# Layer-0 attention with V in column quarters, routing one round deeper, and the clips on GpSimd

## The chip, the cores and the metric

The kernel runs on one core of a Trainium2 chip. The metric is the device time of one execution in microseconds (us), as the median of several runs. The core has a matmul engine (TensorE, here PE; its weight loads are PEld), VectorE (DVE), ScalarE (ACT), GpSimd (POOL) and SyncE (SP), which issues transfers. The engines run their own instruction lists in order and wait for one another on semaphores.

## The reference, cut to what matters

Eight batches of 256 tokens with 256 features go through two layers. The changed code computes layer 0's cross attention and the routing that follows it:

```python
q = hs @ Wq.T + bq; k = at @ Wk.T + bk; v = at @ Wv.T + bv      # 16 heads of 16, 64 context keys
scores = clip(q @ k.T / 4, -50, 50)                             # masked keys: -50
probs = softmax(scores)
ctx = probs @ v                                                 # per head
delta = layernorm(rs * (ctx @ Wo.T + bo)) * gamma + beta
x = x + delta
logits = layernorm(x) @ gate.T; top 8 of 48 kept experts, at most 96 tokens each
```

The routing turns the top 8 of each token into an expert and a place in that expert's list. The expert FFN of layer 0 gathers the rows by these lists, and layer 1 follows; neither is changed.

## The kernel before, in words

Layer 0's attention and routing run as a software pipeline of rounds. In round b, stage 0 works on batch b (statistics of x, normalised `hs`, its transpose, the query), stage 1 on batch b-1 (scores, exponentials, clips, PV, out projection, `delta`), stage 2 on b-2 (x1, `h_rows`, its transpose, router logits, top 8, selection, counts and positions), stage 3 on b-3 (keys of the places, the one-hot tables), stage 4 on b-4 (the slot matmuls). Rounds 5 to 7 are one hardware loop on each engine, the others are written out. In each engine's `body` the order of calls is written by hand and is the order of execution; there is no planner.

The two heads of a pair lie side by side: k_blk and v_blk hold, for each pair of heads r, the even head on partitions 0 to 63 (its 64 keys) and the odd head on 64 to 127. Scores come out with keys on partitions, [128 keys of two heads] x [256 tokens], four groups j of two pairs m. Group j reads rows 32 j to 32 j + 31 of k_blk and the query. ACT takes the exponential of each group (`b_exp`, L633) into `prob`, DVE clips it between two bounds (`b_clip`, L1325), which also applies the mask. PV (`b_pv`, L902) takes `prob` of a pair as the weights, [128 keys] x [128 tokens], and streams 34 columns: 17 for each head, 16 of V and a column of ones that gives the softmax denominator. DVE divides (`b_att`, L1333 and L1335), PE transposes (`b_T`, L911), ACT copies (`b_attT`, L662), PE projects (`b_o`, L918), DVE adds the bias and takes statistics (`b_delta`, L1341). POOL computes the powers of the variances (L437, L463, L465), the masked keys (L448) and x + beta (L454). The logits are L935, the top 8 L1384 to L1391, the counts L946 to L949, the positions L966 and L967, the slots L977.

## Time and profile before

| what | us |
|---|---|
| median of 3 runs | 724.06 |
| lowest and highest | 716.65 and 731.24 |
| the profiled execution | 725.49 |
| its span | 723.7 |
| PE busy in the span | 589.3 (81%) |
| DVE busy | 425.6 (59%) |
| POOL busy | 264.3 (37%) |
| ACT busy | 180.8 (25%) |

The span is the time from the first to the last instruction of the profiled execution; its own time is 1.8 us more. A busy share is an average over parts that have different limits: attention and routing of layer 0 end at 241 us, the expert stage of layer 0 follows until about 440 us, then layer 1. The page also gives the clock that TensorE was granted, in tenths of 2.4 GHz. A timeline merges neighbouring instructions of one line: start, time from the first start to the last end, engine, line, operation, and in brackets how long the engine had stood idle and who released it.

### The profile page before, as it was taken

What the parts mean: (1) busy time and instruction counts of PE and PEld (TensorE: products, weight loads), DVE (VectorE), ACT (ScalarE), POOL (GpSimd) and SP (SyncE); (2) the same over time, 40 slices, a digit from 0 to 9 for tenths busy, and PEclk for the clock granted to TensorE, in tenths of its full rate; (3) what the DMA queues carried; (4) which work ended last, traced back from release to release, by engine and by line L of the source; (5) the groups of instructions that cost most, each with busy time, mean ns of one, the idle gap of its engine ahead of it and who ended that gap; (6) DMA issues with size and microseconds to landing.
All of it is one profiled execution on the core that took longest, in us unless ns stands there. A gap on an engine that the chain in (4) does not pass through costs nothing.

```text
span 723.7 us, 11315 instructions
## 1 busy us (share of the span) xinstructions
PE 589.3 (81%) x3480; PEld 495.7 (68%) x3480; DVE 425.6 (59%) x1271; ACT 180.8 (25%) x391; POOL 264.3 (37%) x323
## 2 busy tenths in 40 slices
PE   4878999999994794765752286999999999999995
PEld 2666988888783573654641154788888879797985
DVE  4455786677766431121228354678777777868574
ACT  1122223222221021111110030424242424243330
POOL 5122221222301476777777431232232323231222
PEclk9866656656665797577786575899999999999998
DMA  5288011000001377567644440000000000000000
GB/s 180 76 264 268 11 33 33 5 27 32 15 18 33 114 205 194 134 154 185 130 66 44 112 128 4 0 2 15 1 16 1 14 0 14 14 2 16 1 16 14
DMA packets 34575, 46.93 MB, mean 65 GB/s; under 512 B 6830, under 2 KB 28342, under 8 KB 34534
## 3 DMA queue, kind: packets, MB, share of 16 engines
q1 hardware_dynamic: 24998, 35.47, 15.5%
q0 software_dynamic: 7680, 10.33, 8.4%
q10 hardware_dynamic: 1856, 0.63, 0.3%
q8 instruction: 21, 0.34, 0.2%
q14 instruction: 20, 0.16, 0.1%
HBM read 32.47 MB, written 13.92 MB: 64 GB/s over the span
## 4 chain that ended last, share of the span: by engine, by line
PE 35%; DMA 12%; issue 10%; POOL 6%; DVE 4%; ACT 1%; POOLq 0%; SPq 0%; DVEq 0%; ACTq 0%
PE bank L91 6%; PE bank L93 5%; PE bank L92 5%; PE bank L1146 4%; PE bank L1168 3%; DMA sum_scratch<-y_a,give 3%; DMA sum_scratch<-x_all,give 3%; DMA sum_scratch<-y_b,give 3%; PE bank L1186 2%; POOL act_low L579 2%; POOL sum_scratch L527 2%; PE bank L1148 1%; PE bank L1080 1%; DMA late<-sum_scratch 1%; PE bank L1161 1%
## 5 line engine op out<-in xcount | busy, mean ns | idle before, releaser
L579 POOL TENSOR_TENSOR act_low<-act,act_high 128x256 fp32r<-128x256 f32 x64 | 47.0, 735 | 113.9 <-DVE act_high L1772 113.9
L91 PE MATMUL bank<-hT,gu_all_cut 128*128 128x256 f32 x256 | 75.7, 296 | 0.0
L92 PE MATMUL bank<-hT_low,gu_all_cut 128*128 128x256 f32 x256 | 72.7, 284 | 0.0
L93 PE MATMUL bank<-hT,late_cut 128*128 128x256 f32 x192 | 54.6, 284 | 0.0
L902 PEld LDWEIGHTS bank<-early,prob 128*128 128x128 f32 x256 | 52.2, 315 | 1.5 <-DVE early L1487 1.5
L902 PE MATMUL bank<-early,prob 128*128 128x34 f32 (+1 forms) x256 | 52.2, 387 | 1.1 <-DVE early L1487 1.1
L802 ACT ACTIVATE silu<-bank 128x256 f32<-128x256 f32 x64 | 23.9, 384 | 116.8 <-PE bank L93 116.8
L91 PEld LDWEIGHTS bank<-hT,gu_all_cut 128*128 128x128 f32 x256 | 49.2, 192 | 2.2 <-issue 2.0
L1784 DVE SCALAR_TENSOR_TENSOR delta<-bank,share_c,delta 128x256 f32<-128x256 f32 x112 | 48.8, 477 | 1.7 <-PE bank L93 1.1
L92 PEld LDWEIGHTS bank<-hT_low,gu_all_cut 128*128 128x128 f32 x256 | 49.3, 193 | 0.2
L1768 DVE TENSOR_TENSOR act<-silu,bank 128x256 f32<-128x256 f32 x64 | 26.8, 419 | 35.9 <-ACT silu L802 35.3
L91 PE MATMUL bank<-down_all_cut,act_high 128*128 128x256 f32 x128 | 40.1, 313 | 6.2 <-POOL act_low L579 5.3
L1080 PE MATMUL bank<-xbT,late 128*96 128x96 f32 x256 | 33.8, 312 | 7.3 <-DVE xbT L1613 6.6
L1146 PE MATMUL bank<-k_blk,qT 128*128 128x512 f32 x64 | 38.3, 684 | 1.6 <-POOL k_blk L565 1.5
L1080 PEld LDWEIGHTS bank<-xbT,late 128*96 128x96 f32 x256 | 32.4, 225 | 9.2 <-issue 4.3
L93 PEld LDWEIGHTS bank<-hT,late_cut 128*128 128x128 f32 x192 | 37.4, 195 | 0.0
L565 POOL TENSOR_TENSOR k_blk<-kT,cst 128x512 f32<-128x512 f32 x16 | 16.4, 1049 | 54.5 <-PE bank L1148 54.5
L93 PE MATMUL bank<-down_all_cut,act_low 128*128 128x256 f32 x128 | 36.2, 283 | 0.0
L1634 DVE TENSOR_TENSOR act<-silu,bank 96x192 f32<-96x192 f32 x24 | 8.4, 350 | 46.5 <-ACT silu L731 46.5
L1613 DVE COPY xbT<-bank 128x384 f32<-128x384 f32 x12 | 6.7, 558 | 48.3 <-PE bank L1067 48.3
L776 ACT ACTIVATE prob<-prob 128x512 f32<-128x512 f32 x32 | 20.2, 631 | 50.5 <-DVE prob L1681 50.5
L1168 PE MATMUL bank<-v_blk,cdup 128*128 128x34 f32 (+1 forms) x256 | 31.7, 281 | 0.9 <-DVE att L1691 0.9
(237 smaller groups left out, 1453.0 us busy)
## 6 DMA issues: line engine op xcount, KB each, us to landing
late<-in_gu SPq DMA_DIRECT2D x8, 768.0 KB, 4.9
late<-in_down SPq DMA_DIRECT2D x8, 384.0 KB, 5.0
x_all<-in_gu SPq DMA_DIRECT2D x4, 768.0 KB, 5.6
sum_scratch<-zrow SPq DMA_DIRECT2D x18, 128.0 KB, 1.9
x_all<-in_x SPq DMA_DIRECT2D x8, 256.0 KB, 2.9
gu_all<-in_gu SPq DMA_DIRECT2D x8, 256.0 KB, 7.9
sum_scratch<-x_all SPq DMA_DIRECT2D x8, 256.0 KB, 2.1
rows_scratch<-h_rows SPq DMA_DIRECT2D x8, 256.0 KB, 2.2
```

What stands on the lines that cost most here:

```text
L91: pe.matmul(out, left[0].bitcast(F32R), right[0].bitcast(F32R), start=start, stop=False)
L92: pe.matmul(out, left[0].bitcast(F32R), right[1].bitcast(F32R), start=False, stop=False)
L93: return pe.matmul(out, left[1].bitcast(F32R), right[0].bitcast(F32R), start=False, stop=stop)
L579: pool.tensor_tensor(act1_low[e % 2][:].bitcast(F32R), act1[e % 2][:], act1_high[e % 2][:], ALU.subtract)\
L776: act.activation(soft[:, u, :], soft[:, u, :], ACT.Exp).then_inc(S["soft_set"], 1)
L802: act.activation(silu1[e % 2][:], banks[5 + e % 2][:, 0:SEQ], ACT.Silu).then_inc(S["silu1_set"], 1)
L902: mm = pe.matmul(banks[PV_BANK[j]][:, 2 * VW * r:2 * VW * r + 2 * VW], prob[:, r % 4, r // 4, P * j:P * j + P], v_blk[0][:, b, r].rearrang ...
L1080: mm = pe.matmul(banks[2 + e // 2][0:INTER0, o:o + CAP], gu0[h][:, k, e, INTER0 * s:INTER0 * s + INTER0], xbT[:, k, CAP * e:CAP * e + CAP] ...
L1146: pe.matmul(o, qT[:, m, P * j:P * j + P], k1_blk[:, m].rearrange("p h c -> p (h c)"), start=True, stop=False)
L1168: mm = pe.matmul(banks[4][:, 2 * VW * r:2 * VW * r + 2 * VW], softT[:, 2 * j + r // 4, P * (r % 4):P * (r % 4) + P], v_blk[1][:, b, r].rea ...
L1768: dve.tensor_tensor(act1[e % 2][:], silu1[e % 2][:], banks[5 + e % 2][:, SEQ:2 * SEQ], ALU.mult)\
L1784: ins = dve.scalar_tensor_tensor(o_rows[:, j, :], banks[7][:, D * j:D * j + D], share_c[:, j, e:e + 1], before, ALU.mult, ALU.add)
```

## The change

PV now has V as its weights: for each of the four pairs g of a half m, `v_blk` [128 keys] x [32 features of two heads], with `prob` of that pair streaming, 256 tokens, into partitions 32 g to 32 g + 31 of bank 3. A second matmul of the same shape with a constant table of ones (four of its 32 columns used over both m) gives the denominators in bank 1. So PV leaves features on partitions, already transposed. ACT copies both out (`b_den`), PE transposes the denominators (`b_denT`), DVE takes reciprocals (`b_rden`), ACT repeats each over the 16 features of its head (`b_spread`), PE transposes that (`b_spread`), and DVE multiplies numerators by it (`b_att`). The old division, transposes of `att` and ones columns of `v_blk` of layer 0 go.

The clips move from DVE to POOL. Counts, weights and positions move from stage 2 (batch b-2) to stage 3 (batch b-3). The order of calls in all four bodies changes, and PE and POOL no longer loop over rounds 5 to 7 but have them written out. DVE's body now runs: weights (b-3), x1, counts (b-3), `h_rows`, statistics of x, keys, choice, `hs`, one-hot tables, `b_rden`, values, top 8 (b-2), `b_att`, selection, `delta`. That part of the diff, table sizes and the layer-1 lines, which only renumber semaphores, are left out here.

```diff
@@ -447,6 +453,12 @@
                     head = cst[:, C_HEAD2 + a:C_HEAD2 + a + 1, None].broadcast_to([P, KC, CTX])
                     pool.tensor_tensor(k_blk[:, :, a, :], src[:, :, b, :], head, ALU.mult).then_inc(S["k_set"], 1)
+            def b_clip(b, j):
+
+                at_least(pool, S["exp_set"], 4 * b + j + 1)
+                v = prob[:, j].rearrange("p m s -> p (m s)")
+                pool.tensor_scalar(v, v, hi[:, b:b + 1], lo[:, 0:1], ALU.min, ALU.max).then_inc(S["clip_set"], 1)
+
             def b_beta(b):
                 hold(pool, S["x1_set"], 2 * b)
...
@@ -468,8 +480,14 @@
                 rstd(b, S["mv_h_set"], mv_h, ve_h, S["ve_h_set"], rstd_h, S["rstd_h_set"])
             def body(b, stages=range(5)):
+                if 1 in stages:
+                    b_clip(b - 1, 0)
                 if 2 in stages:
                     b_rstd2(b - 2)
+                if 1 in stages:
+                    b_clip(b - 1, 1)
+                    b_clip(b - 1, 2)
+                    b_clip(b - 1, 3)
                 if 0 in stages:
                     a_rstd(b)
                     a_keys(b)
...
@@ -656,11 +675,20 @@
                     act.activation(etop[:, j, :], top[:, j, :], ACT.Exp, bias=ntop[:, j:j + 1],
                                    accum_out=den[:, j:j + 1]).then_inc(S["etop_set"], 1)
-            def b_attT(b):
-                at_least(act, S["att_T"], b + 1)
+            def b_den(b):
+                at_least(act, S["pv_mm"], 2 * b + 2)
+                at_least(act, S["den0_T"], b)
+                act.activation(den0[:], banks[1][:, 0:SEQ], ACT.Copy).then_inc(S["den0_set"], 1)
                 at_least(act, S["o_mm"], b)
-                act.activation(attT[:].rearrange("p k s -> p (k s)"), banks[5][:, :], ACT.Copy)\
-                    .then_inc(S["attT_set"], 1)
+                act.activation(attT[:].rearrange("p k s -> p (k s)"), banks[3][:, :], ACT.Copy)\
+                    .then_inc(S["num_set"], 1)
+
+            def b_spread(b):
+                at_least(act, S["rden0_set"], b + 1)
+                at_least(act, S["spread_mm"], b)
+                act.activation(spread[:].rearrange("p j m h d -> p (j m h) d"),
+                               rden0[:].rearrange("p j m h -> p (j m h)")[:, :, None]
+                               .broadcast_to([P, ST * HEADS, DH]), ACT.Copy).then_inc(S["spread_set"], 1)
             def c_wT(b):
                 at_least(act, S["countT_set"], b + 1)
...
@@ -681,23 +709,23 @@
                 if 1 in stages:
                     b_exp(b - 1, 0)
                     b_exp(b - 1, 1)
-                if 3 in stages:
-                    c_w(b - 3)
-                if 2 in stages:
-                    c_hT(b - 2)
-                if 1 in stages:
                     b_exp(b - 1, 2)
                     b_exp(b - 1, 3)
-                if 2 in stages:
-                    c_exp(b - 2)
-                if 1 in stages:
-                    b_attT(b - 1)
+                if 3 in stages:
+                    c_wT(b - 3)
+                    c_w(b - 3)
+                if 1 in stages:
+                    b_den(b - 1)
+                if 2 in stages:
+                    c_hT(b - 2)
                 if 0 in stages:
                     a_hsT(b)
-                if 2 in stages:
-                    c_wT(b - 2)
+                if 1 in stages:
+                    b_spread(b - 1)
                 if 0 in stages:
                     a_q(b)
+                if 2 in stages:
+                    c_exp(b - 2)
             act.wait_ge(S["bias_in"], 16 * 3)
             for b in range(0, 5):
...
@@ -891,25 +919,41 @@
                               k_blk[rows, m].rearrange("p a c -> p (a c)"), qT[rows, m, :],
                               start=True, stop=True).then_inc(S["s_mm"], 1)
-            def b_pv(b, j):
+            def b_pv(b):
                 at_least(pe, S["clip_set"], 4 * b + 4)
-                if j == 0:
-                    at_least(pe, S["att_set"], 2 * b - 1)
-                else:
-                    at_least(pe, S["w_set"], 2 * (b - 1))
-                for r in range(PAIRS):
-                    mm = pe.matmul(banks[PV_BANK[j]][:, 2 * VW * r:2 * VW * r + 2 * VW], prob[:, r % 4, r // 4, P * j:P * j + P],
-                                   v_blk[0][:, b, r].rearrange("p a d -> p (a d)"), start=True, stop=True)
-                mm.then_inc(S["pv_mm"], 1)
-
-            def b_T(b):
-                at_least(pe, S["att_set"], 2 * b + 2)
+                at_least(pe, S["num_set"], b)
+                at_least(pe, S["rden0_set"], b)
+                for m in range(KC):
+                    ones = cst[:, C_ONES + 32 * m:C_ONES + 32 * m + 32]
+                    for g in range(4):
+                        rows = slice(32 * g, 32 * g + 32)
+                        num = pe.matmul(banks[3][rows, SEQ * m:SEQ * m + SEQ],
+                                        v_blk[0][:, b, 4 * m + g].rearrange("p a d -> p (a d)"), prob[:, g, m, :],
+                                        start=True, stop=True)
+                    if m == KC - 1:
+                        num.then_inc(S["pv_mm"], 1)
+                    for g in range(4):
+                        rows = slice(32 * g, 32 * g + 32)
+                        den = pe.matmul(banks[1][rows, 0:SEQ], ones, prob[:, g, m, :], start=m == 0,
+                                        stop=m == KC - 1)
+                den.then_inc(S["pv_mm"], 1)
+
+            def b_denT(b):
+                at_least(pe, S["den0_set"], b + 1)
+                for j in range(ST):
+                    mm = pe.transpose(banks[1][:, SEQ + P * j:SEQ + P * j + P], den0[:, P * j:P * j + P], ident)
+                mm.then_inc(S["den0_T"], 1)
+
+            def b_spread(b):
+
+                at_least(pe, S["spread_set"], b + 1)
                 at_least(pe, S["delta_set"], b)
-                for j in range(ST):
-                    for k in range(KC):
-                        mm = pe.transpose(banks[5][:, SEQ * k + P * j:SEQ * k + P * j + P], att[:, j, P * k:P * k + P], ident)
-                mm.then_inc(S["att_T"], 1)
+                for m in range(KC):
+                    for j in range(ST):
+                        mm = pe.transpose(banks[5][:, SEQ * m + P * j:SEQ * m + P * j + P],
+                                          spread[:, j, m].rearrange("p h d -> p (h d)"), ident)
+                mm.then_inc(S["spread_mm"], 1)
             def b_o(b):
                 at_least(pe, S["attT_set"], b + 1)
...
@@ -982,46 +1024,48 @@
             def body(b, stages=range(5)):
                 first = isinstance(b, int) and b == 1
+                if 1 in stages:
+                    b_s(b - 1, 0)
+                    b_s(b - 1, 1)
+                if first:
+                    values(1)
+                if 3 in stages:
+                    c_count(b - 3)
                 if 4 in stages:
                     d_slots(b - 4, 0)
-                if 1 in stages:
-                    b_s(b - 1, 0)
-                    b_s(b - 1, 1)
-                    if first:
-                        values(1)
-                if 4 in stages:
-                    d_slots(b - 4, 1)
                 if 1 in stages:
                     b_s(b - 1, 2)
                 if first:
                     values(2)
+                if 3 in stages:
+                    c_wT(b - 3)
                 if 1 in stages:
                     b_s(b - 1, 3)
-                if 2 in stages:
-                    c_T(b - 2)
-                    c_l(b - 2)
                 if first:
                     values(3)
                     pe.wait_ge(S["v_set"], 8)
-                    pe.wait_ge(S["vblk_ones"], 4)
-                if 1 in stages:
-                    b_pv(b - 1, 0)
-                    b_pv(b - 1, 1)
-                if 2 in stages:
-                    c_count(b - 2)
-                if 1 in stages:
-                    b_T(b - 1)
+                if 4 in stages:
+                    d_slots(b - 4, 1)
+                if 3 in stages:
+                    c_pos(b - 3)
+                if 1 in stages:
+                    b_pv(b - 1)
+                if 2 in stages:
+                    c_T(b - 2)
                 if 0 in stages:
                     a_T(b)
-                if 2 in stages:
-                    c_wT(b - 2)
-                if 1 in stages:
-                    b_o(b - 1)
+                if 1 in stages:
+                    b_denT(b - 1)
                 if 0 in stages:
                     a_q(b, 0)
+                if 2 in stages:
+                    c_l(b - 2)
+                if 1 in stages:
+                    b_spread(b - 1)
+                if 0 in stages:
                     a_q(b, 1)
-                if 2 in stages:
-                    c_pos(b - 2)
+                if 1 in stages:
+                    b_o(b - 1)
             pe.wait_ge(S["cst_in"], 16)
             for b in range(0, 5):
...
@@ -1318,22 +1362,18 @@
                                             ALU.subtract, ALU.mult)
                 ins.then_inc(S["hs_set"], 1)
-            def b_clip(b, j):
-
-                at_least(dve, S["exp_set"], 4 * b + j + 1)
-                v = prob[:, j].rearrange("p m s -> p (m s)")
-                dve.tensor_scalar(v, v, hi[:, b:b + 1] if isinstance(b, int) else hi[:, bass.ds(b, 1)], lo[:, 0:1],
-                                  ALU.min, ALU.max).then_inc(S["clip_set"], 1)
-
-            def b_att(b, j):
-                at_least(dve, S["pv_mm"], 2 * b + j + 1)
-                at_least(dve, S["att_T"], b)
-                src = banks[PV_BANK[j]][:, 0:HEADS * VW].rearrange("p (h v) -> p h v", v=VW)
-                r = rden[:, j].rearrange("p r a -> p (r a)")
-                dve.reciprocal(r, src[:, :, DH]).then_inc(S["rden_set"], 1)
-                at_least(dve, S["rden_set"], 2 * b + j + 1)
-                dve.tensor_tensor(att[:, j, :].rearrange("p (h d) -> p h d", d=DH), src[:, :, 0:DH],
-                                  r[:, :, None].broadcast_to([P, HEADS, DH]), ALU.mult).then_inc(S["att_set"], 1)
+            def b_rden(b):
+                at_least(dve, S["den0_T"], b + 1)
+                at_least(dve, S["spread_set"], b)
+                src = banks[1][:, SEQ:2 * SEQ].rearrange("p (j g n) -> p j g n", j=ST, g=4)[:, :, :, 0:4]
+                dve.reciprocal(rden0[:].rearrange("p j m (g a) -> p j g m a", a=2),
+                               src.rearrange("p j g (m a) -> p j g m a", a=2)).then_inc(S["rden0_set"], 1)
+
+            def b_att(b):
+                at_least(dve, S["spread_mm"], b + 1)
+                at_least(dve, S["num_set"], b + 1)
+                v = attT[:].rearrange("p k s -> p (k s)")
+                dve.tensor_tensor(v, v, banks[5][:, :], ALU.mult).then_inc(S["attT_set"], 1)
             def b_delta(b):
                 at_least(dve, S["o_mm"], b + 1)
```

The first place is PE's list in a round in the middle of the rounds, before the change:

```order
L977 MATMUL bank<-xb_a,y_b 96x96 x8
L890 MATMUL bank<-qT,k_blk 128x256 x4
...
L928 MATMUL bank<-cst,h_rows 128x128 x4
L935 MATMUL bank<-gate,hT 128x128 x4
L902 MATMUL bank<-early,prob 128x34 x16
...
L911 MATMUL bank<-cst,att 128x128 x4
L871 MATMUL bank<-cst,hs 128x128 x4
L955 MATMUL bank<-cst,wsel 128x128 x2
L918 MATMUL bank<-wo,attT 128x256 x4
L877 MATMUL bank<-hsT,wq 128x256 x4
```

The same round after the change, from the scores on (L931 are V's quarters, L938 the ones, L945 the denominators, L954 the spread reciprocals, L905 the query, L962 the out projection):

```order
L999 MATMUL bank<-cst,wsel 128x128 x2
...
L931 MATMUL bank<-prob,early 32x256 x4
L938 MATMUL bank<-prob,cst 32x256 x4
...
L972 MATMUL bank<-cst,h_rows 128x128 x4
L899 MATMUL bank<-cst,hs 128x128 x4
L945 MATMUL bank<-cst,den 128x128 x2
L905 MATMUL bank<-hsT,wq 128x256 x2
L979 MATMUL bank<-gate,hT 128x128 x4
L954 MATMUL bank<-cst,spread 128x128 x4
...
L962 MATMUL bank<-wo,attT 128x256 x4
```

PV now stands ahead of the `h_rows` transposes and the logits, the query is in two halves around logits and spread, and the out projection ends the round, with the next round's scores right behind it.

The second place is POOL's list of a round, before:

```order
L435 TENSOR_SCALAR ve_h<-mv_h 128x2
L437 TENSOR_TENSOR rstd_h<-ve_h,half 128x2
L435 TENSOR_SCALAR ve_a<-mv_a 128x2
L437 TENSOR_TENSOR rstd_a<-ve_a,half 128x2
L448 TENSOR_TENSOR k_blk<-early,cst 128x2x64 x2
L454 TENSOR_TENSOR xbeta<-x_all,beta 128x256 x2
```

and after the change:

```order
L460 TENSOR_SCALAR prob<-prob,hi,lo 128x512
L441 TENSOR_SCALAR ve_h<-mv_h 128x2
L443 TENSOR_TENSOR rstd_h<-ve_h,half 128x2
L460 TENSOR_SCALAR prob<-prob,hi,lo 128x512 x3
L441 TENSOR_SCALAR ve_a<-mv_a 128x2
L443 TENSOR_TENSOR rstd_a<-ve_a,half 128x2
```

The last three clips stand behind `rstd_h` of the batch before, so they wait for what that waits for.

## Rows read from the trace of the kernel before

**Rows 1.** The page: TensorE's granted clock in 40 slices of the span.

```profile
PEclk9866656656665797577786575899999999999998
```

**Rows 2.** Busy time by stretch: PE, PEld, DVE, ACT, POOL, granted clock, DMA.

```profile
140.00:180.00 40.00, 37.31 (x183) 32.45 (x181) 28.67 (x95) 12.05 (x33) 9.59 (x18) 0.64 0.09 29
```

**Rows 3.** Timeline of PE: start, length, line, operation, shape, records, idle before.

```profile
21.51 1.12 PE L890 MATMUL bank<-qT,k_blk 32*128 32x256 f32 x4
...
28.64 3.89 PE L902 MATMUL bank<-early,prob 128*128 128x34 f32 x32 [1.11 <-DVE early L1487]
...
50.19 6.88 PE L902 MATMUL bank<-early,prob 128*128 128x34 f32 x32
...
131.75 0.29 PE L946 MATMUL bank<-ones_b,selsum 128*128 128x128 bf16 x1 [0.70 <-DVE sel L1405]
...
132.37 1.11 PE L911 MATMUL bank<-cst,att 128*128 128x128 f32 x4
...
134.55 3.57 PE L918 MATMUL bank<-wo,attT 128*128 128x256 f32 x8
137.96 1.89 PE L877 MATMUL bank<-hsT,wq 128*128 128x256 f32 x8
...
140.22 1.68 PE L977 MATMUL bank<-xb_a,y_b 128*96 128x96 bf16 x8
141.82 1.14 PE L890 MATMUL bank<-qT,k_blk 32*128 32x256 f32 x8
...
144.54 1.92 PE L890 MATMUL bank<-qT,k_blk 32*128 32x256 f32 x8
146.98 1.12 PE L928 MATMUL bank<-cst,h_rows 128*128 128x128 f32 x4 [0.52 <-DVE h_rows L1377]
148.78 2.07 PE L935 MATMUL bank<-gate,hT 128*128 128x128 f32 x8 [0.69 <-ACT hT L627]
150.65 6.94 PE L902 MATMUL bank<-early,prob 128*128 x32
...
201.82 6.88 PE L902 MATMUL bank<-early,prob 128*128 128x34 f32 x32
```

**Rows 4.** Busy time by stretch, columns as in rows 2: granted clock third from last.

```profile
137.00:138.00 1.00, 1.00 (x4) 0.74 (x4) 0.00 (x0) 0.00 (x0) 0.00 (x0) 0.53 0.00 0
...
144.00:145.00 1.00, 1.00 (x8) 0.77 (x9) 0.70 (x5) 0.15 (x1) 0.04 (x1) 0.88 0.52 179
...
256.00:258.00 2.00, 2.00 (x11) 1.69 (x11) 0.35 (x1) 0.33 (x1) 1.49 (x2) 0.65 0.43 117
...
274.00:276.00 2.00, 0.00 (x0) 0.00 (x0) 0.00 (x0) 0.00 (x0) 1.70 (x2) 0.62 0.95 227
```

**Rows 5.** Timeline: POOL's `rstd_h` in the loop; out projection's end and `rstd_h` in the drain.

```profile
145.26 0.80 POOL L437 TENSOR_TENSOR rstd_h<-ve_h,half 128x2 f32<-128x2 f32 x1
...
213.76 0.38 PE L918 MATMUL bank<-wo,attT 128*128 128x256 f32 x1
...
220.19 0.71 POOL L437 TENSOR_TENSOR rstd_h<-ve_h,half 128x2 f32<-128x2 f32 x1
```

**Rows 6.** Groups by line: busy us, mean ns of one, idle before and its releaser.

```profile
L1325 DVE TENSOR_SCALAR prob<-prob,hi,lo 128x512 f32<-128x512 f32 x32 | 16.4, 543 | 8.9 <-ACT prob L633 8.9
...
L662 ACT ACTIVATE attT<-bank 128x512 f32<-128x512 f32 x8 | 4.8, 598 | 51.9 <-PE bank L911 51.9
...
L1341 DVE TENSOR_TENSOR delta<-bank,bo 128x512 f32<-128x512 f32 x8 | 5.5, 692 | 22.1 <-PE bank L918 22.1
...
L429 POOL COPY cdup<-cT 128x1024 f32<-128x1024 f32 x2 | 2.0, 1034 | 4.0 <-DMA cT<-in_ctxT 4.0
...
L565 POOL TENSOR_TENSOR k_blk<-kT,cst 128x512 f32<-128x512 f32 x16 | 16.4, 1049 | 54.5 <-PE bank L1148 54.5
```

**Rows 7.** Timeline of the drain: the last batch's logits and DVE's top chain.

```profile
223.53 2.08 PE L935 MATMUL bank<-gate,hT 128*128 128x128 f32 x8 [0.69 <-ACT hT L627]
...
226.63 0.17 DVE L1391 TENSOR_SCALAR ntop<-top 128x2 f32<-128x2 f32 x1
```

111 lines of the change are left out of this document (55 added, 56 removed).

## The prediction, before the changed kernel had run

> **What bounds the kernel now.** I read the page first: TensorE's granted clock stands at about 0.6 over the first third of the span and near full only in layer 1 [rows 1]. The changed code lies in the first 241 us, so the next view is the busy time by stretch: between 140 and 180 us PE is busy 37.3 of 40 us, DVE 28.7, ACT 12.1, POOL 9.6 [rows 2]. PE sets the pace there, then, and the view to read is PE's timeline of one round [rows 3]. Seven PV groups start from 50.19 to 201.82 us, so a round takes 151.63 / 6 = 25.3 us. One of them, from 124.1 to 150.65, is PV 6.9, count 0.6, transposes of `att` and `hs` 2, out projection 3.57, query 1.89, slots and scores 6.2, transposes of `h_rows` 1.1, router logits 2.07, and only some 2 us of waiting. The windows say at which clock: up to 137 us at 0.50 (1.2 GHz), then 1.00 (2.4 GHz) until 144.7, then 0.50 again [rows 4]. It rose after 3.3 us of the 256-column out projection, never in the 34-column PV. The same work costs 0.85 us a matmul of 256 columns at the low level (137.96 - 134.55 over four) and 0.43 at the high one (the query's 1.89 less a tail of 0.17 until the last result is out, over four).
>
> The fourth view is the chain that leads out of one round into the next [rows 5]: out projection, `delta` and its statistics on DVE, three small POOL instructions, x1 and its statistics on DVE, two more on POOL. From the end of the out projection to the end of `rstd_h` it is 220.90 - 214.14 = 6.8 us in the drain and 146.06 - 138.12 = 7.9 inside the hardware loop. Before, PE covers it with slots and scores.
>
> **PV, removed and added.** Gone are 16 matmuls per batch whose weights are `prob` [128x128] for 34 columns: 6.9 us. In their place stand 16 of weights [128x32] (8 for V, 8 for ones) that stream 256 columns, in four column quarters. The nearest rows for quarters are the scores, where each j uses a row quarter of its own (a float32 matmul leaves two records): one j alone, four records, takes 1.12 us at the high level (at 21.51), and two j's, eight records, take 1.14; at the low level eight take 1.92, where two matmuls one behind the other are 1.7 [rows 3]. So two quarters ran side by side at no extra. If column quarters do the same, PV is four matmuls deep: 4 x 0.43 + 0.2 = 1.9 us at the high level, 4 x 0.85 + 0.2 = 3.6 at the low. If none runs beside another, it is 16 deep: 6.9 and 13.7. I take four deep, by the scores row, as the same array in the same 32-wide pieces. Four deep at the low level is the same stream as the out projection, in which the clock rose after 3.3 us here; I take a rise after 2.6, and so 2.6 + 1.0 / 2 = 3.1 us.
> The Trainium skill ("TensorE: Matmul & The Clock Gate", Part 3, Measured speedup vs the span model) has three column tiles at 2.38 times, not 3. By that ratio PV would be 3.1 / 0.79 = 3.9 us and the total about 6 us later than mine; the scores row, 1.14 against 0.86 plus a tail, shows no such loss, and I keep it.
>
> **New on PE.** Two transposes of the denominators and four of the spread reciprocals, against four of `att` gone: 6 x 0.22 against 4 x 0.22, net +0.4 us. They lie in the tail counted below.
>
> **POOL and what queues behind it.** The four clips leave DVE (4 x 0.543 us [rows 6]); DVE is not the bound, so that saves nothing by itself. On POOL no clip is in the trace. A one-input COPY of twice the size takes 1.034, so 0.52 plus overhead is the floor, 0.65; a two-input TENSOR_TENSOR of the same 128x512 takes 1.049 and is the ceiling [rows 6]. I take 0.9, nearer the ceiling since the clip has two operands read per partition.
> The Trainium skill ("GPSIMD Engine Reference", section 4.1, Engine selection) warns that elementwise work there is about twice as slow as on DVE. By twice 0.543 a clip is 1.09, and the total 4 us later than mine; no row here shows a POOL clip.
> The order is what counts: clip 0, then the two instructions of `rstd_h`, which wait for the chain of rows 5, and only then clips 1, 2 and 3, behind which PV waits. So PV starts 6.8 + 3 x 0.9 = 9.5 us after the previous out projection, and 7.9 + 2.7 = 10.6 in the three rounds where DVE and ACT keep their loop: 10.1 on average. PE has less than that to do meanwhile: scores 3.8, slots 3.4, three small routing groups of about 0.6 each (the first is 131.75 to 132.37), 9.0 at the low level [rows 3]. It will idle about one microsecond. Queued behind the clips on POOL are `rstd_a`, the keys and `xbeta`; `hs` is needed only after PV and the `h_rows` transposes, some 3 us later, which covers them.
>
> **The tail, PV's end to the out projection's end**, at the high level: `h_rows` and `hs` transposes 0.9 each, denominators 0.4, first query half 0.9, logits 1.0 (half of 2.07). From the logits DVE's top chain takes 226.80 - 225.61 = 1.2 [rows 7], then the new product from a bank 0.69 [rows 6] with hops of 0.3, while PE does the spread transposes 0.9 and the second query half 0.9, so 2.2; then out projection 1.8 and 0.5 of hops: 8.6 us. ACT's added copies (0.4 and 0.6 by the 0.598 row of a 128x512 copy [rows 6]) and its spread of 0.6 finish inside the transposes. All at the low level, it is 12.3. Does the high level last? In the expert stage it lasted from 257 to 275 us through groups of matmuls with gaps; in a round it fell after 7 us, in slots and scores [rows 4]. The tail is more like the first. I let half of the rounds lose it before the out projection (+1.4): 9.3 us on average.
>
> **Sum.** New round: 10.1 + 3.1 + 9.3 = 22.5 against 25.3, so -2.8 x 6 = -16.6 us. Last PV to the end of its out projection: 12.3 before (214.14 - 201.82), 3.1 + 7.3 after (no `hs`, no query), -1.9. Drain: count, weights and positions of the last batch now come after the slots of the batch before, where PE ran those slots beside DVE's choice; I count +2.0 (two slot groups 3.4, less the 1.4 that the choice takes and that then ran beside them). The first two PVs: the first starts at 28.64 at the high level and falls from 3.9 to 1.9, but the spread chain and out projection behind it are longer, and the second is set by the chain of rows 5: nothing, unless x arrives late. Unrolled loops on PE and POOL: nothing, hidden in PE's idle microsecond. SP's queue issues the same stores in the same rounds. Everything from the expert stage on only moves. Together -16.5: 725.5 - 16.5 = 709.0 for the profiled execution, and as that stands 1.4 above the median of 724.06, **708 us** for the median.
>
> **Rivals.**
> 1. The clock does not rise in PV but only in the out projection, as now [rows 4]. PV 3.6, tail 12.0, round 25.7: +2.6, last tail +0.8, drain +2: 730. For it: in a round it rose nowhere else. Against: the new PV streams what the out projection streams. Chance 0.15.
> 2. Slower: column quarters do not run side by side. Weights of all quarters go through the same 128 rows, where the scores' groups have rows of their own. PV then takes 2.6 + 11.1 / 2 = 8.1 us, +5.0 on eight PVs less 16.5: +23, 747. It decides from a PV of 3.1 + 16.5 / 8 = 5.2 us on, and is 2% slower from 7.0. Chance 0.12.
> 3. POOL's clips are slowed by DVE's work, as DVE's sum of two tiles may be by POOL's. A clip of 1.8 adds 3 x 0.9 x 7 = 19: 727. Against: DVE then runs one-input work. Chance 0.07.
> 4. The high level also holds through scores and slots: PV 1.9, tail 8.6, round 20.6: -28 - 3.9 + 2 = -30: 694. Against: it fell there so far. Chance 0.13.
> That the change does not do what it says can be left out: the instruction orders show it.
> My forecast, 708 with 700 to 719 as its own range (clip 0.65 or 1.05: -2 or +3; all or none of the high level held: 8 either way), has 0.50. The rest, 0.03, is a stall that I have not seen.
>
> **Range and chances.** 693 to 733 takes in rivals 1, 3 and 4 and leaves out 2 and the tails. Runs of this kernel spread by 1% either way, so 2% is about what can be told from no change: faster is below 709.6, slower above 738.5. Faster: 0.6 of my case and all of rival 4 and a little of the tails, 0.45. Slower: rival 2 and a little, 0.15. Within: 0.40.
>
> **What would show it.** Eight records per quarter of the new PV in under 4 us (rival 2 if over 7); its start 9.5 to 10.6 us after the out projection's end, released by POOL's clip; a granted clock of 1.00 within 4 us of its start; PV starts 22 to 23 us apart; POOL clips near 0.9 us; the last slots end some 17 us sooner. The forecast fails if PV waits for something other than the clips, above all for `h_rows` or the positions, or if the tail waits longer for DVE's top chain than the 0.4 us counted.

## The result: 696 us against 725, 3.6% faster

The changed kernel takes **696.25 us** (median of 4 runs, 694.78 to 697.71) against 724.56 for the kernel before, a ratio of 0.9644 (95% interval 0.9564 to 0.9725). The ratios here and below leave out slow executions, which lie over 1.5% above the fastest of their kernel (731.24 us of the kernel before is one), so they need not equal the quotients of the medians. The forecast was 708, with a range of 693 to 733 and 700 to 719 as its own; the result is inside the first and below the second. The profiled execution took 697.7 us, its span is 695.9 us (before 723.7), and TensorE's mean granted clock rose from 0.805 to 0.844.

The page's line of granted clock, as in [rows 1]:

```profile
PEclk9977877887756976787875576999999999999998
```

Slices 3 to 11 (36 to 199 us before) stood at 5 to 6; now they are 7 to 8. The timeline of PE (start, length, line, operation, shape, records, idle before) holds the first two PVs and out projection, one whole round, the last out projection, and the place where the layer-0 attention ends:

```profile
27.92 0.64 PE L931 MATMUL bank<-prob,early 128*32 128x256 f32 x8 [1.10 <-DVE early L1528]
...
34.72 1.99 PE L962 MATMUL bank<-wo,attT 128*128 128x256 f32 x8
46.32 1.08 PE L931 MATMUL bank<-prob,early 128*32 128x256 f32 x8 [6.25 <-POOL prob L460]
...
134.67 1.08 PE L931 MATMUL bank<-prob,early 128*32 128x256 f32 x8 [1.50 <-POOL prob L460]
135.53 1.08 PE L938 MATMUL bank<-prob,cst 128*32 128x256 f32 x8
136.38 1.07 PE L931 MATMUL bank<-prob,early 128*32 128x256 f32 x8
137.23 0.65 PE L938 MATMUL bank<-prob,cst 128*32 128x256 f32 x8
137.81 0.66 PE L972 MATMUL bank<-cst,h_rows 128*128 128x128 f32 x4
138.60 0.66 PE L899 MATMUL bank<-cst,hs 128*128 128x128 f32 x4
139.10 0.38 PE L945 MATMUL bank<-cst,den 128*128 128x128 f32 x2
139.95 1.13 PE L905 MATMUL bank<-hsT,wq 128*128 128x256 f32 x4 [0.47 <-ACT hsT L658]
140.91 1.05 PE L979 MATMUL bank<-gate,hT 128*128 128x128 f32 x8
141.80 0.60 PE L954 MATMUL bank<-cst,spread 128*128 128x128 f32 x4
142.24 1.03 PE L905 MATMUL bank<-hsT,wq 128*128 128x256 f32 x4
143.92 1.99 PE L962 MATMUL bank<-wo,attT 128*128 128x256 f32 x8 [0.65 <-DVE attT L1376]
...
178.19 1.08 PE L931 MATMUL bank<-prob,early 128*32 128x256 f32 x8
...
186.31 1.99 PE L962 MATMUL bank<-wo,attT 128*128 128x256 f32 x8 [1.41 <-DVE attT L1376]
...
215.37 5.54 PE L1095 MATMUL bank<-cT,wk 128*128 128x512 f32 x8
```

PV is four groups of eight records, 0.85 us apart, about 3.4 us in all; before it was 6.9 [rows 3]. The six rounds from the second PV to the last take (178.19 - 46.32) / 6 = 21.98 us, before 25.27. The clock, by stretch of one microsecond (PE, PEld, DVE, ACT, POOL, granted clock, DMA), against [rows 4]:

```profile
117.00:118.00 1.00, 0.76 (x7) 0.52 (x5) 0.96 (x2) 1.00 (x3) 0.00 (x0) 1.00 0.00 0
...
130.00:131.00 1.00, 1.00 (x8) 1.00 (x7) 0.74 (x4) 0.33 (x1) 0.00 (x0) 0.74 0.19 65
...
137.00:138.00 1.00, 1.00 (x18) 0.36 (x8) 0.96 (x4) 0.04 (x1) 0.79 (x2) 0.84 0.25 49
```

It is at 1.00 (2.4 GHz) from 116.8 to 130.5 us (the 1 us stretches at both ends read 0.58 and 0.74), 13.7 us in the round of the PV at 112.56, where before it was 7 us [rows 4]. Behind the seven PVs from the second on it was on for 10.2 us four times and 13.7 three times; before it was 6.8 each time. It rises at the end of PV or behind it, not in its middle: over the seven rounds 2.7 to 6.0 us after PV's start, 4.3 for the PV at 112.56 and 2.7 for that at 134.67, whose last half microsecond has it. Otherwise PV runs at 0.50 (1.2 GHz). In the round of 112.56 about everything from the transposes to the out projection, and then most of the scores and slots of the next round, run at 1.00.

POOL's timeline and its group of clips, which answers to the first of [rows 6] (groups: busy us, mean ns | idle before):

```profile
131.47 0.71 POOL L443 TENSOR_TENSOR rstd_h<-ve_h,half 128x2 f32<-128x2 f32 x1
132.18 2.44 POOL L460 TENSOR_SCALAR prob<-prob,hi,lo 128x512 f32<-128x512 f32 x3
```

```profile
L460 POOL TENSOR_SCALAR prob<-prob,hi,lo 128x512 f32<-128x512 f32 x32 | 26.2, 826 | 7.5 <-ACT prob L652 7.5
```

This is the chain that the prediction built PV's start on: `rstd_h`, three clips behind it, and PV 0.05 us after the last.

**Where the time went.** The kT matmuls of layer 1 are the clean mark for the end of the changed part: 240.72 us before, 215.37 now, -25.35. The mark in the kernel before:

```profile
240.72 5.13 PE L1052 MATMUL bank<-cT,wk 128*128 128x512 f32 x8
```

It splits into -0.7 at the first PV, -3.15 up to the second, -19.8 in six rounds, -2.2 from the last PV to the end of its out projection, and +0.5 in the drain (from there to the mark). The other -2.45 of the span's -27.8 lies behind that mark. From the mark to the first gate product of layer 1's experts the profiles of this study took between 207.2 and 216.2 us, in an order that follows no edit; from the gate product to the end it was 269 us before and after, and 265.5 to 269.1 in the others. So a profile's span swings by up to 9 us in the one part and 3.6 in the other for a reason outside the change that I didn't find, and below I compare medians by their intervals and rounds by their traces.

### The profile page after: what moved, and what is told of

Its sections match the earlier page's. It is cut to its first block, busy times and chain, and to the rows that moved or that the text cites. A ratio compares the mean times of both kernels' runs of the same rounds, so it can differ in the third digit from the quotient of the medians.

```text
span 695.9 us, 11227 instructions
## 1 busy us (share of the span) xinstructions
PE 554.2 (80%) x3496; PEld 441.1 (63%) x3496; DVE 409.8 (59%) x1221; ACT 187.7 (27%) x407; POOL 285.3 (41%) x355
## 4 chain that ended last, share of the span: by engine, by line
PE 37%; DMA 12%; issue 10%; POOL 6%; DVE 4%; ACT 1%; POOLq 1%; DVEq 0%; SPq 0%; ACTq 0%
PE bank L94 6%; PE bank L96 5%; PE bank L95 5%; PE bank L1189 5%; DMA sum_scratch<-x_all,give 4%; DMA sum_scratch<-y_b,give 4%; DMA sum_scratch<-y_a,give 4%; PE bank L1211 3%; PE bank L1229 2%; POOL act_low L598 2%; PE bank L1173 2%; PE bank L1191 1%; POOL sum_scratch L546 1%; PE bank L1123 1%; PE bank L1204 1%
## 5 line engine op out<-in xcount | busy, mean ns | idle before, releaser
L1798 DVE TENSOR_TENSOR act<-silu,bank 128x256 f32<-128x256 f32 x64 | 26.9, 420 | 36.1 <-ACT silu L830 35.4
L472 POOL TENSOR_SCALAR ve_d<-mv_d,rs 128x2 f32<-128x2 f32 x8 | 4.4, 549 | 80.6 <-DVE mv_d L1389 80.6
L1211 PE MATMUL bank<-v_blk,cdup 128*128 128x34 f32 (+1 forms) x256 | 30.2, 273 | 0.9 <-DVE att L1721 0.9
L918 PE MATMUL bank<-qT,k_blk 32*128 32x256 f32 x128 | 30.0, 432 | 1.0 <-ACT prob L652 1.0
```

The lines of the kernel that those rows point to most:

```text
L918: pe.matmul(banks[1 + j % 2][:, SEQ * m:SEQ * m + SEQ], k_blk[rows, m].rearrange("p a c -> p (a c)"), qT[rows, m, :], start=True, stop=Tru ...
L1211: mm = pe.matmul(banks[4][:, 2 * VW * r:2 * VW * r + 2 * VW], softT[:, 2 * j + r // 4, P * (r % 4):P * (r % 4) + P], v_blk[1][:, b, r].rea ...
L1798: dve.tensor_tensor(act1[e % 2][:], silu1[e % 2][:], banks[5 + e % 2][:, SEQ:2 * SEQ], ALU.mult)\
```

## Experiments

All are timed beside the kernel before, whose median was 719.7, 719.1 and 720.9 us in the three sessions, so ratios are what is compared. The changed kernel was timed only beside the 724.56 above; against 719 to 721 its ratio would be 0.966 to 0.968, so a difference of 0.003 to it says nothing. "Round" is the mean of the last four PV distances, which in the kernel before is 25.6 and in the changed one 22.0; an early long round, told below, isn't in it. By the medians clips_on_dve would have 0.980 and old_pv_new_order 1.023; for the others of these sessions ratio and medians agree within 0.002.

| kernel | median us | ratio (95%) | round |
|---|---|---|---|
| changed | 696.3 | 0.9644 (0.9564 to 0.9725) | 22.0 |
| clips_on_dve | 705.5 | 0.9751 (0.9689 to 0.9812) | 23.2 |
| new_pv_old_order | 728.8 | 1.0111 (1.0067 to 1.0155) | 27.3 |
| old_pv_new_order | 736.5 | 1.0188 (1.0123 to 1.0254) | 27.3 |
| deeper_only | 727.8 | 1.0101 (1.0060 to 1.0142) | 26.9 |
| counts_last | 739.9 | 1.0272 (1.0208 to 1.0335) | 29.9 |
| quarter_by_quarter | 721.5 | 1.0016 (0.9988 to 1.0044) | 24.6 |
| filler_before_pv | 696.3 | 0.9676 (0.9622 to 0.9729) | 22.6 |
| no_clips | 690.6 | 0.9561 (0.9480 to 0.9643) | 20.8 |
| two_clips_first | 692.3 | 0.9618 (0.9559 to 0.9677) | 21.7 |
| att_first | 694.2 | 0.9663 (0.9591 to 0.9734) | 21.1 |
| hs_first | 688.5 | 0.9538 (0.9470 to 0.9605) | 20.8 |
| hs_first_filler | 685.9 | 0.9510 (0.9460 to 0.9560) | 20.8 |

### Which part of the change is it?

**The quarters without the new order.**

```diff
 # PE, one round; POOL without clips, DVE with them as before
-b_s0 b_s1 c_count(b-3) slots c_wT(b-3) ... c_pos(b-3) b_pv c_T a_T b_denT a_q0 c_l b_spread a_q1 b_o
+slots b_s0 b_s1 slots b_s2 b_s3 c_T c_l b_pv c_count(b-2) b_denT a_T c_wT(b-2) b_spread a_q0 a_q1 b_o c_pos(b-2)
```

> PV in column quarters with its denominators, but counts, weights and positions back at batch b-2, the clips on DVE and the order of calls on all engines as before the change (PE and POOL still without loops). My theory (PV itself is the main gain): PV 3.6 instead of 6.9 us, but the way to the out projection through denominators, reciprocals and spread is some 1.5 us longer than what hides it there, so -1.8 a round, 707 us (700 to 714). Rival (the order, with routing a round deeper, brings the gain): 720 us or more. In the windows the clock should rise at the end of PV and stay up through the out projection and the query; if it only rises in the out projection, the new order is what holds it.

It took 728.8 us, slower than the kernel before: my figure missed, the rival's held. (Its clips are on DVE, too, so it lacks three things of the changed kernel: the order, the depth and the move of the clips.) Its PE timeline:

```profile
128.03 0.89 PE L931 MATMUL bank<-prob,cst 128*32 128x256 f32 x8
131.22 0.23 PE L983 MATMUL bank<-ones_b,selsum 128*128 128x128 bf16 x1 [2.29 <-DVE sel L1446]
...
132.97 1.12 PE L892 MATMUL bank<-cst,hs 128*128 128x128 f32 x4 [1.07 <-DVE hs L1355]
...
135.16 3.62 PE L898 MATMUL bank<-hsT,wq 128*128 128x256 f32 x8
```

PV is as short as in the changed kernel, and the clock rises at its end; but behind it PE waits 2.3 us for DVE's selection and 1.1 for `hs`, which the old PV had covered with its 6.9 us. By the query (3.62 us for eight records, twice the 1.89 of [rows 3]) the level is low again: it was at 1.00 from 128.6 to 132.0 us, mostly over those waits, and rose again only at 138.8. So PV gave about 3.5 us, and the way from its end to the end of the out projection grew to 11.4 to 11.7 us, from 5.5 to 7.1. PE and POOL have no loops here either, so writing them out is not by itself what makes the changed kernel faster.

**The new order without the quarters.**

```diff
 # PE: the order of the changed kernel, V streaming against prob as before
-b_pv(b - 1)                # quarters
+b_pv(b - 1, 0); b_pv(b - 1, 1)   # prob [128x128] as weights, 34 columns
```

> PV as before the change (prob as weights, 34 columns, division on DVE, transposes of att), but the order of calls, the deeper routing, the clips on GpSimd and the written-out loops of the changed kernel. My theory (PV's stream raises the clock, and without it the tail runs at the low level): PV starts 10 us after the out projection, 6.9 us, tail 11.7 less what the out projection gains when the clock rises in it: round 27.5, 740 us (732 to 748). Rival (the order itself shortens the round and holds the clock): round 24.5 or less, 720 us or less. The granted clock in the query and the logits decides: 0.50 by my theory, 1.00 by the rival.

736.5 us, as I expected, and slower than before too. Its PE timeline and the clock:

```profile
133.17 7.04 PE L918 MATMUL bank<-early,prob 128*128 128x34 f32 x32 [1.35 <-POOL prob L454]
...
142.65 2.07 PE L896 MATMUL bank<-hsT,wq 128*128 128x256 f32 x4 [0.69 <-ACT hsT L656]
144.52 1.91 PE L951 MATMUL bank<-gate,hT 128*128 128x128 f32 x8
```

```profile
147.00:148.00 1.00, 1.00 (x5) 0.82 (x4) 0.86 (x5) 0.60 (x1) 0.00 (x0) 0.50 0.00 0
148.00:149.00 1.00, 1.00 (x6) 0.90 (x5) 0.97 (x6) 0.21 (x1) 0.00 (x0) 0.89 0.00 0
```

The clock rises only when the out projection begins at 148.5, so first query half and logits take 3.8 us (142.65 to 146.43) instead of the 2.0 above, and PV 7.0. **Each half of the change costs 1 to 2%, both together gain 3.6%;** the second half is order, depth and clips in one.

**Only one batch deeper.**

```diff
 # from new_pv_old_order
-b_pv c_count(b-2) b_denT a_T c_wT(b-2) ... b_o c_pos(b-2)
+b_s1 c_count(b-3) slots b_s2 c_wT(b-3) b_s3 slots c_pos(b-3) c_T c_l b_pv b_denT a_T b_spread a_q0 a_q1 b_o
```

> The quarters in the old order (728.8 us), with one thing of the new order: the counts, weights and positions of the routing are taken one batch later (b - 3), at the places in the round that the changed kernel gives them; the clips stay on VectorE and h_rows, its transposes and the logits stay ahead of PV. Theory D, the depth is what matters, since it takes the 2.3 us wait for the selection and the 1.1 us wait behind it for hs out of the tail: 12.5 us from the end of the out projection to PV, 3.5 for PV, 8 for the tail, a round of 24.0 instead of 26.2, 716 us (710 to 720). Rival E, the place of h_rows and of the logits (behind PV) matters as much: they stand on the path ahead of PV at the low level (1.1, 0.7 and 2.1 us), the high level then ends in the tail as before, and the round stays at 25.5 to 26: 724 to 730.

727.8 us: the depth alone is worth nothing, E's figure, though the round is 26.9 us and not E's 25.5 to 26. But the trace says more than E did. From PV's start to the end of the out projection it takes 10.9 us (126.51 to 137.41; 10.5 to 11.9 in the last four rounds) where new_pv_old_order took 15.1: most of the waits did go, and this tail ran at 1.00 (the next two only in part). It came back ahead of PV, which starts 15.4 us behind the out projection instead of 12.5. DVE's timeline:

```profile
147.12 0.26 DVE L1469 TENSOR_SCALAR off<-bank 128x96 f32<-128x96 f32 x1 [2.77 <-PE bank L1002]
...
148.18 0.73 DVE L1418 TENSOR_SCALAR h_rows<-x_all,mv_h,rstd_h 128x256 f32 x2
```

DVE waits 2.8 us for the positions' matmuls, which on PE now stand behind all scores and slots, and `h_rows` is queued behind that wait on DVE. So this edit added a wait of its own, and it can't price E's argument alone: `h_rows`, its transposes and the logits (from 148.97 to 152.77, 3.8 us at 0.50) stand on the path ahead of PV, and 2.8 us stand in front of them.

**The counts behind the out projection, not deeper.**

```diff
 # from new_pv_old_order
-b_pv c_count(b-2) b_denT a_T c_wT(b-2) b_spread a_q0 a_q1 b_o c_pos(b-2)
+c_pos(b-3) ... b_pv b_denT a_T b_spread a_q0 a_q1 b_o c_count(b-2) c_wT(b-2)
```

> The quarters in the old order (728.8 us) with one thing undone: the selection, its weights and its counts leave the middle of the round and stand behind the out projection, and the positions in the next round. In the old order TensorE waited 2.3 us behind PV for the selection, and 1.1 more for hs behind it, and the clock was at the low level through the query. Mine: the round loses the 2.3 us and most of the 1.1, and the tail runs at the high level: 26.2 to about 23.5 us in a round, 710 us (704 to 718). Rival, the old order loses by its logits and h_rows ahead of PV and the clips on VectorE: 724 or more.

739.9 us. My figure missed; it lies in the rival's "724 or more", but neither theory has it slower than its parent, new_pv_old_order, by 11 us. PE's timeline shows why:

```profile
120.03 0.44 PE L992 MATMUL bank<-cst,wsel 128*128 128x128 f32 x2 [2.90 <-DVE wsel L1453]
```

The weights are behind `delta` on DVE, PE waits for them, and the next scores are queued on PE behind that wait. A round of 29.9 us. In the changed kernel, too, the weights are computed behind `delta` and are ready 3.5 us after the out projection (127.7 against 124.25 us in the trace), but since this work may be a batch late, its transposes stand behind two groups of scores, the counts, half of the slot matmuls and one more group of scores, and PE reaches them at 128.2 without a wait. The extra round of depth is what allows that place, by the program's order; no run has the new order without the depth.

### Is it the side-by-side quarters, and what of the clock?

**The same sixteen products, written quarter by quarter.**

```diff
-for m in range(KC): for g in range(4): values(g, m);  for g in range(4): sums(g, m)
+for g in range(4): for m in range(KC): values(g, m);  for m in range(KC): sums(g, m)
```

> The changed kernel with the sixteen products of a batch written quarter after quarter (two of values and two of weight sums in one quarter, then the next quarter), and the same work otherwise. In the changed kernel four quarters side by side take 0.86 us at the low level (PV 3.4 us, starts of the groups 0.85 apart). Theory A, quarters overlap only where neighbouring instructions lie in different quarters: of 16 products only the last of one quarter meets the first of the next, 13 steps of 0.86 us = 11.1 us at the low level or about 7 with a rise inside it, the round 3.5 to 7 us longer, 725 to 755 us. Rival B, the quarters run side by side whatever the order: PV 3.4 to 3.7 us and 696 us (690 to 702).

721.5 us: A's direction, and its mechanism in part, 25 us above the changed kernel where A had 29 to 59. PE's timeline at the low level:

```profile
120.15 1.92 PE L930 MATMUL bank<-prob,early 128*32 128x256 f32 x4 [0.23 <-POOL prob L460]
121.86 0.63 PE L937 MATMUL bank<-prob,cst 128*32 128x256 f32 x1
121.87 0.64 PE L930 MATMUL bank<-prob,early 128*32 128x256 f32 x1
122.29 0.63 PE L937 MATMUL bank<-prob,cst 128*32 128x256 f32 x1
```

Records start 0.43 us apart, and the sums of one quarter run beside the values of the next, two at a time (I had counted only the last beside the first). This PV takes 6.2 us, 2.7 longer, and the eight together 23 us more; the tails, in which the high level now begins earlier, give 5 back, and the kT mark is 19 us later (234.34). The rest lies in the stage behind, which took 216.2 us in its profile, the longest of all. So the order of the instructions, not the quarters as such, gives the gain; written round robin, 32 records take 3.42 us, 0.107 apiece against 0.427 for one alone: four quarters ran at 4.0 times one. The Trainium skill ("TensorE: Matmul & The Clock Gate", Part 3, Measured speedup vs the span model) has 2.38 times for three column tiles of 512 columns; for these four, float32 products of 256 columns, no loss is to be seen, and the measurement decides.

**Work for TensorE ahead of PV.**

```diff
+for i in range(3):          # never read
+    pe.matmul(banks[3][:, 0:SEQ], ident, cst[:, 0:SEQ], start=True, stop=True)
 b_pv(b - 1)
```

> The changed kernel with three unused products of 128x256 (into PV's bank, never read) on TensorE ahead of its wait for the clips, where it idles 0.9 to 1.5 us in a round; about 0.43 us each at the low level. They test what sets the rise of the clock to 1.00, which comes 2.5 to 3.5 us after PV's start and so after PV. Theory A, the rise follows from TensorE having worked without a break: it comes 1 us or more earlier behind PV's start, the second half of PV runs at the high level, PV 2.5 to 3.0 us instead of 3.6, and the time falls by 8 x 0.6 to 1.0 us to 688 to 692. Rival B, the rise does not depend on this idle time: PV 3.6 us, 696 (or 697 to 700 where a filler reaches past the clips). Rival C, the high level is a stretch of fixed length from its rise, so that an earlier rise is paid back: it ends earlier too, in the scores or slots, whose matmuls then are hidden behind the clips; no change in the tail.

696.3 us, the time of B and C, by the mechanism of A. PE's timeline and the clock:

```profile
111.16 2.89 PE L945 MATMUL bank<-cst 128*128 128x256 f32 x6
113.98 0.97 PE L931 MATMUL bank<-prob,early 128*32 128x256 f32 x8
```

```profile
128.00:129.00 1.00, 1.00 (x5) 0.47 (x3) 0.21 (x3) 0.29 (x1) 0.90 (x3) 0.69 0.00 0
```

I had priced a filler at 0.43 us; a product of 256 columns is two records and 0.85 at the low level [rows 3], so three took 2.9 us, and PV starts 11.5 us behind the out projection on average instead of 10.0. The rise came 0.7 us into PV and PV took 2.3 us here; over the last six it took 2.4 on average instead of 3.6, which paid for most of the delay. In this round the high level also ended earlier, at 128.4 us after a rise at 114.7, 13.7 us as in the changed kernel's round above, which is what C said. Over all rounds C does not hold: the high level lasted 10.2 to 17.1 us here, 13.6 on average, and 11.7 in the changed kernel. So there is no fixed length, and the earlier rise was not paid back. Where it ends early it costs scores and slots, which stand beside the clips.

### What sets the round now?

**The clips.**

```diff
-pool: b_clip(b-1, 0) b_rstd2(b-2) b_clip(b-1, 1) b_clip(b-1, 2) b_clip(b-1, 3) ...
+pool: b_rstd2(b-2) ...            # PV waits for the exponentials
```

> The changed kernel without the four clips (left out of the computation altogether); PV waits for the exponentials instead. In the changed kernel TensorE is idle 1.50 us ahead of PV for the last clip, and has finished the positions' matmuls 1.50 us before that. Mine: of the 2.4 us that three clips take behind rstd_h only this 1.5 us stands on the path: 8 x 1.5 = 12 us at most, and hs (0.2 to 0.5 us late as it is) takes part of it: 6 x 1.0 to 1.2 plus the first rounds, 687 us (684 to 691), the kT matmuls of layer 1 at about 207 us instead of 215.4. Rival, hs bounds the round and not the clips: 694 or more. Rival, POOL free of clips speeds VectorE's small instructions beside it and rstd_a: 683 or less.

690.6 us, inside my range, and a round of 20.8, 1.2 shorter. PV follows the positions without a wait, and the wait for `hs` behind it is the one that shows now:

```profile
133.53 1.08 PE L921 MATMUL bank<-prob,early 128*32 128x256 f32 x8
...
138.65 0.66 PE L889 MATMUL bank<-cst,hs 128*128 128x128 f32 x4 [0.57 <-DVE hs L1351]
```

The clips cost 1.2 us of the 2.44 that stand behind `rstd_h`. The kT mark lies at 212.5 and not at 207: one round was 28.1 us, and that is told below.

**The clips back on DVE, otherwise the changed kernel.**

```diff
-pool: b_clip(b - 1, 0..3)
+dve: ... b_h(b - 2), b_clip(b - 1, 0..3), a_stat(b) ...
```

> The changed kernel with its four clips back on DVE, all four behind the h_rows instructions; the rest as changed. My theory (GpSimd's part in the gain is small, since DVE was not the bound): PV starts 7.6 + 4 x 0.54 = 9.8 us after the previous out projection instead of 10.0, but DVE reaches hs some 2 us later, and the hs transposes behind PV then wait 0.7 us: 6 x 0.5 = +3, 697 to 703 us. Rival (the move to GpSimd carries the gain, by unloading DVE): over 710 us, with PE waiting on DVE by several us a round. Rival (the clips on GpSimd hurt by slowing DVE beside them): under 692 us.

705.5 us, just above my range. The ratio is 1.1% above the changed kernel's (the intervals, from 0.9689 and to 0.9725, still overlap), the median 9 us above and the kT mark 7.4 us later (222.79): the move to POOL is worth about 1%. Part of it is at the start, where the first PV waits 3.15 us for a clip that is queued on DVE behind the values (30.91 instead of 27.92); the rest is in `a_stat` and `hs`, which then stand behind four clips and hold PE 0.4 to 0.9 us in a round, and in PV's wait for the last clip, 1.75 us in two rounds and 2.46 in the last.

**Two clips ahead of `rstd_h`, and two more moves.**

```diff
 # two_clips_first, POOL
-b_clip(0) b_rstd2 b_clip(1) b_clip(2) b_clip(3)
+b_clip(0) b_clip(1) b_rstd2 b_clip(2) b_clip(3)
 # att_first, also DVE
-c_top(b - 2) b_att(b - 1)
+b_att(b - 1) c_top(b - 2)
 # hs_first, also DVE
-c_pos(b - 3) c_choice(b - 3) a_norm(b)
+c_pos(b - 3) a_norm(b) c_choice(b - 3)
```

> The changed kernel with clips 0 and 1 ahead of rstd_h on GpSimd, and 2 and 3 behind it. My theory (PV's start is rstd_h plus three clips): one clip of 0.83 less on the way, so PV starts 0.8 us sooner in each of seven rounds, 690 to 692 us. Rival (something else would end PE's wait then, the positions or the exponentials of the last group): no change, 695 to 698 us. Rival (clip 1 delays rstd_h and with it h_rows): slower, 698 us or more.

> The kernel of two clips ahead of rstd_h (692.3 us) with one more move: on VectorE the multiply of attT by the spread shares stands ahead of the top-8 of the logits instead of behind it. The out projection waits 0.5 to 0.65 us for that multiply in each round. Mine: the wait goes, 7 to 8 rounds x 0.5 to 0.6 = 4 us, 688 us (685 to 691). Rival: the multiply then waits on VectorE for the spread transposes, the top-8 and all behind it come 0.7 us later, the selection's work then stands in front of delta's, and the chain behind the out projection is later by as much: 692 to 695.

> att_first (two clips ahead of rstd_h, the multiply of attT ahead of the top-8; 694.2 us, the kT matmuls of layer 1 at 209.9 us of its profile, rounds of 20.8 us) with hs computed ahead of the choice of slots on VectorE instead of behind it. There the transposes of hs wait 0.5 us for it. Mine: that wait goes, 0.3 to 0.5 us a round, kT at 206 to 208 us and 690 to 692 in all, where the stage behind it (207 to 216 us from kT to the first gate product in the profiles so far) can hide as much. Rival, the choice then comes later, and with it the slot matmuls of the next round: 694 to 698.

> hs_first with one unused product of 128x256 (0.9 us at the low level) on TensorE ahead of its wait for the clips, which is 0.3 to 0.9 us there. With three of them (2.9 us, past the clips) the rise of the clock came during PV instead of at its end, PV fell from 3.6 to 2.3 - 2.9 us, and the 1.0 to 1.2 us by which they delayed PV took all of it back. Mine: one product costs PV nothing or 0.1 to 0.3 us and brings the rise 0.5 to 0.9 us forward, 0.2 to 0.4 us a round, 1 to 3 us below hs_first, which a measurement of this kernel may not tell. Rival: it delays PV more than it gives, the same or 1 to 3 us above.

The rounds are 21.7, 21.1, 20.8 and 20.8 us. two_clips_first halved PV's wait for the clips (1.50 to 0.75 us), att_first took away the 0.65 us ahead of the out projection, and hs_first the wait for `hs`. The times are 692.3, 694.2, 688.5 and 685.9 us. two_clips_first came out where I had it. att_first is above what I expected, in the rival's range, and the rival's mechanism is in its trace: the counts come later on DVE, and PE waits for them ahead of PV,

```profile
128.55 0.20 PE L1012 MATMUL bank<-map_b,countT 128*128 128x48 bf16 x1 [1.11 <-DVE countT L1466]
```

so that PV starts 9.5 to 11.6 us behind the out projection, where it was 9.2 to 9.7 in two_clips_first. Its kT mark at 209.9 us is the earliest but for one even so; what that won lay in the stage behind, which took 215.7 us in its profile. hs_first is 2 us below my figure, but its kT mark is at 211.4 and not at 206 to 208. Between neighbours nothing can be told; hs_first_filler against the changed kernel can, 0.9510 (to 0.9560) against 0.9644 (from 0.9564), 1.4% better. That it is better than hs_first is open: the rounds are equal (PV is 0.5 us shorter and starts 0.5 us later), and the difference of the profiles comes from one round (24.1 against 26.9 us), again the one below.

**A round that no edit explains.** Four of the five kernels with shorter rounds have one long round early: 27.0 us in two_clips_first, 26.9 in hs_first, 28.1 in no_clips, 24.1 in hs_first_filler. att_first has none (20.7). DVE's timeline in hs_first, in the changed kernel and in att_first:

```profile
69.46 0.74 DVE L1421 TENSOR_SCALAR h_rows<-x_all,mv_h,rstd_h 128x256 f32<-128x256 f32 x2 [7.02 <-DMA rows_scratch<-h_rows]
```

```profile
68.12 0.74 DVE L1417 TENSOR_SCALAR h_rows<-x_all,mv_h,rstd_h 128x256 f32<-128x256 f32 x2 [3.40 <-DMA rows_scratch<-h_rows]
```

```profile
66.59 0.73 DVE L1421 TENSOR_SCALAR h_rows<-x_all,mv_h,rstd_h 128x256 f32<-128x256 f32 x2 [1.36 <-DMA rows_scratch<-h_rows]
```

`h_rows` is a single buffer and waits for its last store. That store is issued at 59.3 us in the changed kernel and at 59.8 in hs_first, behind a series of loads of expert weights that keep the DMA at 360 to 380 GB/s until about 66 us, and lands 8.7 us later in the changed kernel, where the median of its stores is 2.2. Before, `h_rows` of that round was due at 70.1 us and found the store landed. So a faster kernel runs into a moment that the rounds do not move: the wait is 0 before, 3.4 in the changed kernel, 7.0 in hs_first, where the tail of that round is 13.8 us instead of 7.2 to 7.5. In att_first SP came to the store at 57.2, and it had landed by 66.6; in two_clips_first at 61.8, landed by 69.5 after a wait of 6.0. What moves SP by over 4 us was not looked into, and part of what separates these kernels' times is this. I did not test another place for those loads or a second buffer.

## Why the prediction was right, point by point

- **PV**, 3.1 us: four deep was right (32 records in 3.42 us), so rival 2 fell. The rise 2.6 us in was not: it came 2.7 to 6.0 us in, in five of seven rounds later than the 4 us that I gave as a sign, and PV ran almost wholly at the low level, about 3.5 us. Under by 0.4. (The first PV, at the high level, took the 1.9 that I gave it.)
- **From out projection to PV**, 10.1 us: measured 9.4, 9.6, 10.1, 10.4, 10.4 and 9.9 in the six rounds, mean 10.0. The chain through `rstd_h` and three clips was right, a clip is 0.826 us, not 0.9. The Trainium skill ("GPSIMD Engine Reference", section 4.1, Engine selection) has GpSimd about two times slower for elementwise work with two inputs, and roughly at line rate with one. I had left out that condition: the clip has one input tensor, with two bounds read per partition. Against DVE's 0.543 it is 1.52 times here, between the two. Rival 3 fell.
- **The tail**, 9.3 us with half of the rounds losing the high level: the term that was mis-sized. No round lost it before its out projection began, and with PV at 3.5 the six tails are 8.6, 9.4 (the round with the late store), 8.6, 8.2, 7.7 and 8.4, mean 8.5. The 8.6 that I worked out for the high level was right in size, although in most rounds the first transposes still ran at the low level; the +1.4 in half of the rounds was not. Rival 4 asked the right question with a half answer: the level did hold into scores and slots, for 10.2 or 13.7 us in all, but not into the next PV, whose 1.9 us it needed. Its 694 is closer to the 696 than my 708, and that is luck: its round of 20.6 was 21.98, and the start, which it too had at nothing, made up for it.
- **Rounds together**: 22.5 forecast, 21.98 measured, -19.8 us instead of -16.6.
- **Start**, "nothing": -3.9 us, the step that failed outright. That the chain of [rows 5] and the clips set the second PV was right (9.6 us behind the out projection, by my own sum 9.5), but I did not compare it with what stood there before: 11.3 us, with `h_rows` transposes and logits ahead of PV. And from the first PV to the out projection's end it is 8.8 us instead of 10.3, where I let the longer spread chain take back all that PV gave; it took 0.5 of 2.0. With the first PV 0.7 us earlier, these are the 3.9.
- **Drain**, +2.0: +0.5. **Last tail**, -1.9: -2.2. **Unrolled loops**: nothing, and no trace contradicts it. **What follows**, "only moves": -2.45 in the profiles, inside that stage's own swing.
- **Rival 1** (rise only in the out projection) is what the old PV does in the new order; that kernel is 17 us slower than the one before, for this and the waits together. In the changed kernel it fell.

The profile's span is 11 us below the forecast: -3.2 in the rounds, -3.9 at the start, -1.5 in the drain, -0.3 in the last tail, -2.45 behind the mark. All five lie on one side; only inside the round does PV's +0.4 stand against the tail's -0.8. So the mechanism of a round was right, and its size to half a microsecond; the clock in the tail and the start are what the range had to cover. The experiments add what the prediction did not say: the parts do not add up here. The chain's 10 us come with the new order alone (9.5 to 10.3 us in old_pv_new_order); the tail at 8.5 us only with the quarters and the order together.

## What to carry to other kernels

A shorter matmul group on the engine that sets the pace was worth something here only once PE no longer waited for what it had hidden; let such work be a whole round later, so that it can stand behind work that is ready, and not directly in front of the next work that is. Read a timeline of each engine for what the late instruction blocks. Write products for different column quarters round robin. And after a gain, look for the one round in which a buffer waits for a transfer whose time does not move with the kernel.
